# A conditioned residual block with a GRU on eight cores: wo on the block sums, gamma and beta spread by TensorE

## The chip, the cores and the metric

The kernel runs as one program on the eight cores of one Trainium2 chip. Cores 0, 2, 4 and 6 each take one row of the batch, the odd cores run the same program on zeros. The metric is the device time of the slowest core in microseconds (us). The kernel before takes 253.07 us (median of three runs, 252.88 to 255.54).

## What is computed

For each batch row there is x of 512 steps by 512 channels. Two layers follow each other.

The first takes the sums of x over eight blocks of 64 steps (`block_repr`, 8 x 512), makes keys from them, turns these into eight weights by a softmax and adds the weighted sum, projected, to every step:

```
block_repr = inputs.reshape(B, n_blocks, block_size, H).sum(axis=2)
keys = jnp.einsum('bnh,kh->bnk', block_repr, Wk)
keys = keys / rms * rms_weight
scores = jnp.einsum('bnh,h->bn', keys, q)
attn = jax.nn.softmax(scores, axis=-1)
attended = jnp.einsum('bn,bnh->bh', attn, block_repr)
proj = jnp.einsum('bsh,kh->bsk', attended, Wo)
x = inputs + proj
out = (x - mu) / jnp.sqrt(var + EPS) * ln_gamma + ln_beta
```

The result is added to x and gives x1. The second layer is a GRU over the 512 steps of x1, whose states are added to x1 for the output.

## The kernel before, in words

One `nc.Block` holds a hand-written program for each engine; semaphores order them. It has two stages.

**The opening.** SP issues the loads x (tiles 0 and 2), wk, wo, w_ih (4), w_hh (4). ScalarE's queue issues x tiles 1 and 3, the short rows q and rms_weight, the start state, the biases, and last beta and gamma, each spread from one row of DRAM to 128 partitions (L347, L348). TensorE runs products on a blank tile whose results nobody reads (`warm`, L679; `WARM` holds their counts), then 16 small products of x with a two-column selector (L688), which give the block sums transposed: column c of `brT` holds channels c*128 to c*128+127. VectorE copies them to SBUF (L483). Keys come from four products with wk (L695); ScalarE and VectorE take mean square and dot product (L354, L490) and a score (L493 to L499), TensorE brings the scores to all partitions (L702), VectorE and ScalarE make the exponentials (L502 to L360). VectorE then divides (L508, L510), weights the block sums (L512, L515) and widens the result to 128 equal columns (L517); four products with wo give the projection on all partitions at once (L710). GpSimd adds beta to x in the meantime (L288). VectorE adds x (L529), takes moments (L534, L537), normalizes (L546, L551); TensorE turns x1 (L719), ScalarE copies it out (L364).

**The GRU.** The sequence is solved in 12 sweeps over 8 items (two halves of time by four chunks of channels). The first sweep multiplies x1 by w_ih in fp32 (L762), five sweeps use fp16 states (L792), then one in between, four fine ones and a last one. The order of each engine's steps is written by hand as lags (`steps`). The first product of the first item waits for the first two turned tiles of x1 and for all of w_ih. After the last sweep TensorE turns the states, VectorE adds x1, SP stores.

A bank of PSUM that matters: `p_x[1]` is `p_z[2]`, `p_x[0]` is `p_z[3]`.

Of the kernel before, what the change touches and what calls it, by code (L numbers as in the profile page):

```python
# [40 lines left out]
WARM = (26, 4, 25, 18, 40, 28)  # L41
# [6 lines left out]
def cond_resid_gru(nc, x, h0, q, rms_w, wkT, woT, ln_g, ln_b, w_ih, w_hh, b_ih, b_hh, out):  # L48
# [11 lines left out]
    with ExitStack() as ctx:  # L60
        def sb(name, shape, dt=F32):
            return ctx.enter_context(nc.sbuf_tensor(name, shape, dt))
# [20 lines left out]
        wq_b = sb("wq_b", [SUM_BLOCKS, D])  # L83
        gamma_b = sb("gamma_b", [P, D])
# [16 lines left out]
        soft = sb("soft", [P, 4, SUM_BLOCKS])  # L101
        softs = sb("softs", [P, 4])
        wtd = sb("wtd", [P, C, SUM_BLOCKS])
        att = sb("att", [P, C])
        att_b = sb("att_b", [P, C, P])
# [30 lines left out]
        def halves(t):  # L136
# [22 lines left out]
        (wk_in, wo_in, wih_in, whh_in, rows_in, norm_in, bias_in, id_zero, id_made, consts, q_made, br_done,  # L159
         br_ready, keys_done, key_sq, key_dot, key_rms, key_inv, score_made, score_wide, score_out, score_sb,  # L160
         top_made, low_made, exp_made, den_inv, attn_made, weighted, att_made, att_wide, proj_done, xb_ready, whh_diff_ready, steps_far, far_ready, far_within,
# [6 lines left out]
            "wk_in wo_in wih_in whh_in rows_in norm_in bias_in id_zero id_made consts q_made br_done br_ready "  # L168
            "keys_done key_sq key_dot key_rms key_inv score_made score_wide score_out score_sb top_made low_made "
            "exp_made den_inv attn_made weighted att_made att_wide proj_done xb_ready whh_diff_ready steps_far far_ready far_within y_ready stats_ready "  # L170
            "mv_ready std_ready rstd_ready xg_ready x1_ready x1_turned x1T_ready starts brz_ready whh16_ready "
            "whh_low_ready at_mid_ready rn_done z_done z_ready seeded grz_ready r_ready gi16_ready base_high_ready base_low_ready "
            "ident16_made rhn_ready base_n_ready npre_ready n_ready add_ready h_ready d_ready "
            "moved_ready sq_ready still_ready still_sum still_read flag_ready out_turned out_ready out_stored "
            "warm_ready r_products r_grz r_rz r_rhn r_npre r_n r_add r_new r_moved r_sq r_still r_h r_sum r_read "
            "r_turned r_out r_stored").split()]
# [84 lines left out]
        with nc.Block() as block:  # L261

            @block.sync
            def _(sp):

                for n in range(0, N, 2):
                    sp.dma_start(x_sb[:, n, :], x[n * P:n * P + P, :]).then_inc(x_in[n], 16)
                sp.dma_start(wk_sb[:], wkT.rearrange("(c p) n -> p c n", p=P)).then_inc(wk_in, 16)
                sp.dma_start(wo_sb[:], woT.rearrange("(c p) n -> p c n", p=P)).then_inc(wo_in, 16)
                for c in range(C):  # L270
                    sp.dma_start(wih_sb[:, c, :], w_ih[c * P:c * P + P, :]).then_inc(wih_in, 16)
                for c in range(C):
# [66 lines left out]
            def _(act):  # L339
                for n in range(1, N, 2):  # L340
                    act.dma_start(x_sb[:, n, :], x[n * P:n * P + P, :]).then_inc(x_in[n], 16)
# [5 lines left out]
                act.dma_start(beta_b[:], ln_b.partition_broadcast(P)).then_inc(norm_in, 16)  # L347
                act.dma_start(gamma_b[:], ln_g.partition_broadcast(P)).then_inc(norm_in, 16)  # L348
# [3 lines left out]
                act.activation(root[:], eps_col[:], ACT.Sqrt)  # L352
                act.wait_ge(keys_done, 1)
# [6 lines left out]
                act.activation(soft[:, 2, :], soft[:, 1, :], ACT.Exp, accum_out=softs[:, 1:2]).then_inc(exp_made, 1)  # L360

# [107 lines left out]
            def _(dve):  # L469
# [15 lines left out]
                dve.tensor_tensor(wq_b[:], q_b[:], rw_b[:], ALU.mult).then_inc(q_made, 1)  # L485

# [22 lines left out]
                dve.wait_ge(den_inv, 1)  # L509
# [17 lines left out]
                dve.wait_ge(proj_done, 1)  # L527
                def summed(n):
                    dve.tensor_tensor(y[:, n, :], x_sb[:, n, :], p_x[1][:], ALU.add).then_inc(y_ready, 1)  # L529
# [9 lines left out]
                def normed(n):  # L539
# [3 lines left out]
                    dve.wait_ge(norm_in, 32)  # L543
# [129 lines left out]
            def _(pe):  # L673
# [24 lines left out]
                warm(WARM[2])  # L698
# [23 lines left out]
                def products(i):  # L722
# [9 lines left out]
                    if i == 2:  # L732

                        pe.wait_ge(x1T_ready, N)
                    if i >= RN_BANKS:

                        j = i - RN_BANKS
                        pe.wait_ge(n_ready, j + 1)
# [225 lines left out]
```

## Time and profile before

| | us |
|---|---|
| median of three runs | 253.07 |
| the profiled execution, as the metric | 254.74 |
| its longest core span (core 1) | 253.0 |
| its shortest core span (core 0) | 247.7 |
| start of the first w_ih product, core 0, core 1, core 3 | 36.08, 39.67, 41.29 |

The profiled execution is 1.7 us above the median. The page shows core 3; the answers of the trace are of core 1 unless a row's group names another. A line number is that of the kernel before. An instruction in fp32 on TensorE is recorded as two matmuls.

### The profile page before, as it was taken

The numbers are of one execution on the slowest core, as the hardware profiler recorded it, in microseconds if no ns is written. First come the engines' busy times: TensorE is split into PE (matmuls) and PEld (weight loads), VectorE is DVE, ScalarE is ACT, GpSimd is POOL, SyncE is SP. The second block draws the span as 40 slices with busy tenths as digits, with TensorE's granted clock in tenths as the row PEclk, the third lists the DMA queues.
The fourth block names the chain that finished last, engine by engine and source line by source line (L and its number), as shares of the span: only waits on it lengthen the run. The fifth ranks groups of instructions, "written<-read, shape, count | busy, mean of one in ns | idle before, by whom it ended". The sixth has DMA issues, their size and how long they took to land.

```text
span 252.9 us, 5369 instructions; the slowest of 8 cores (247.7 to 253.0 us)
## 1 busy us (share of the span) xinstructions
PE 237.7 (94%) x1809; PEld 196.8 (78%) x1809; DVE 188.4 (74%) x408; ACT 170.0 (67%) x500; POOL 122.3 (48%) x174
## 2 busy tenths in 40 slices
PE   7989596999999999999999999988999999999992
PEld 5816275888888888888888888876788888888781
DVE  0004569343777699999999997987888888888885
ACT  0205004444685887777777858897888888988982
POOL 1003300222322444444444427998777777777971
PEclk9659899999999999999999999999999999999998
DMA  6899991000000000000000000000000000000013
GB/s 135 227 223 287 325 326 65 3 0 0 0 4 0 0 0 3 5 1 3 0 0 3 1 3 1 3 0 0 4 1 3 0 4 1 3 0 0 3 44 124
DMA packets 4139, 11.39 MB, mean 45 GB/s; under 512 B 768, under 2 KB 768, under 8 KB 4112
## 3 DMA queue, kind: packets, MB, share of 16 engines
q1 hardware_dynamic: 3072, 9.96, 12.7%
q10 hardware_dynamic: 1040, 1.10, 2.4%
q8 instruction: 14, 0.23, 0.4%
q14 instruction: 13, 0.11, 0.1%
HBM read 10.01 MB, written 1.05 MB: 44 GB/s over the span
## 4 chain that ended last, share of the span: by engine, by line
PE 60%; DVE 13%; ACT 5%; issue 4%; POOL 3%; ACTq 0%; POOLq 0%; DVEq 0%
PE p_rn L792 23%; PE p_z L792 11%; PE p_rn L762 11%; PE p_z L762 5%; PE p_rn L781 3%; PE p_rn L783 3%; DVE p_rn L595 2%; DVE p_rn L604 2%; DVE h L626 2%; PE p_rn L774 1%; PE p_z L774 1%; ACT y L388 1%; DVE wih_sb L580 1%; DVE xb L649 1%; POOL d L319 1%
## 5 line engine op out<-in xcount | busy, mean ns | idle before, releaser
L309 POOL TENSOR_TENSOR add<-wo_sb,x_sb 128x256 f32<-128x256 f32 x96 | 69.7, 726 | 69.8 <-ACT x_sb L423 50.2
L792 PE MATMUL p_rn<-d,whh 128*128 128x256 f16 x320 | 56.0, 273 | 2.8 <-POOL d L319 2.8
L792 PE MATMUL p_rn<-h,whh 128*128 128x256 f16 x320 | 54.8, 273 | 0.0
L423 ACT ACTIVATE x_sb<-p_rn 128x256 f32<-128x256 f32 x96 | 36.8, 384 | 12.4 <-DVE p_rn L592 4.4
L792 PE MATMUL p_z<-d,whh 128*128 128x256 f16 x160 | 43.6, 273 | 0.0
L792 PE MATMUL p_z<-h,whh 128*128 128x256 f16 x160 | 43.6, 272 | 0.0
L392 ACT ACTIVATE wk_sb<-p_rn 128x256 f32<-128x256 f32 x80 | 30.8, 385 | 14.7 <-PE p_rn L792 14.2
L604 DVE TENSOR_TENSOR p_rn<-p_rn,gi 128x256 f32<-128x256 f32 x88 | 38.0, 432 | 2.8
L792 PEld LDWEIGHTS p_rn<-d,whh 128*128 128x128 f16 x320 | 29.5, 98 | 11.4 <-POOL d L319 8.1
L626 DVE TENSOR_TENSOR_SCAN h<-p_z,h,add 128x256 f16<-128x256 f32 x48 | 35.8, 746 | 0.1
L792 PEld LDWEIGHTS p_rn<-h,whh 128*128 128x128 f16 x320 | 31.0, 98 | 4.2 <-DVE h L626 0.3
L405 ACT ACTIVATE p_z<-p_z 128x256 f32<-128x256 f32 x80 | 32.1, 401 | 0.0
L626 DVE TENSOR_TENSOR_SCAN h_cur<-p_z,h_cur,add 128x256 f32<-128x256 f32 x40 | 29.7, 742 | 2.0 <-POOL add L309 2.0
L404 ACT ACTIVATE wo_sb<-p_z 128x256 f32<-128x256 f32 x80 | 31.0, 387 | 0.0
L762 PE MATMUL p_rn<-x1T,wih_sb 128*128 128x256 f32 x128 | 29.0, 380 | 0.7 <-ACT x1T L364 0.7
L762 PEld LDWEIGHTS p_rn<-x1T,wih_sb 128*128 128x128 f32 x128 | 24.2, 190 | 4.1 <-ACT x1T L364 0.9
L319 POOL TENSOR_TENSOR d<-h_cur,h 128x256 f16<-128x256 f32 x40 | 27.0, 674 | 0.6 <-DVE h_cur L626 0.5
L595 DVE SCALAR_TENSOR_TENSOR p_rn<-p_rn,bhh_sb,wk_sb 128x256 f32<-128x256 f32 x48 | 22.6, 472 | 2.5 <-ACT y L388 2.2
L598 DVE TENSOR_TENSOR p_rn<-p_rn,wk_sb 128x256 f32<-128x256 f32 x40 | 17.3, 431 | 9.7 <-ACT wk_sb L392 9.5
L293 POOL CAST gi_sb<-gi 128x512 f16<-128x512 f32 x8 | 4.9, 609 | 32.9 <-DVE gi L571 32.9
L679 PE MATMUL p_rn<-blank 128*128 128x256 f16 x141 | 18.8, 297 | 1.1 <-DVE blank L470 1.1
L781 PE MATMUL p_rn<-wih_sb,ident 128*128 128x256 f16 x80 | 19.6, 273 | 0.0
(133 smaller groups left out, 405.2 us busy)
## 6 DMA issues: line engine op xcount, KB each, us to landing
wih_sb<-w_ih SPq DMA_DIRECT2D x4, 768.0 KB, 22.9
whh_sb<-w_hh SPq DMA_DIRECT2D x4, 768.0 KB, 27.3
wk_sb<-wkT SPq DMA_DIRECT2D x1, 1024.0 KB, 11.9
wo_sb<-woT SPq DMA_DIRECT2D x1, 1024.0 KB, 20.8
out<-xb SPq DMA_DIRECT2D x4, 256.0 KB, 2.1
x_sb<-x ACTq DMA_DIRECT2D x2, 256.0 KB, 6.8
x_sb<-x SPq DMA_DIRECT2D x2, 256.0 KB, 6.6
beta_b<-ln_b ACTq DMA_DIRECT2D x1, 256.0 KB, 12.9
```

The source lines that it names most:

```text
L309: pool.tensor_tensor(add[:, i % SLOTS, :], zc[:, i % SLOTS, :], nt[:, i % SLOTS, :], ALU.mult).then_inc(add_ready, 1)
L319: pool.tensor_tensor(d16[(i // ITEMS + 1) % 2][:, chunk(i), cols], states_out(i)[:, chunk(i), cols], at_mid[:, chunk(i), cols], ALU.subtra ...
L392: act.activation(rs[:, i % SLOTS, :], products_r(i), ACT.Sigmoid).then_inc(r_ready, 1)
L404: act.activation(zc[:, i % SLOTS, :], pre, ACT.Sigmoid, scale=-1.0)
L405: act.activation(update(i), pre, ACT.Sigmoid).then_inc(z_ready, 1)
L423: act.activation(nt[:, i % SLOTS, :], products_n(i), ACT.Tanh).then_inc(n_ready, 1)
L595: dve.scalar_tensor_tensor(out=products_n(i), in0=products_n(i), scalar=b_n, in1=r, op0=ALU.add, op1=ALU.mult).then_inc(rhn_ready, 1)
L604: dve.tensor_tensor(products_n(i), products_n(i), gi[:, chunk(i), GATE_N, seg(i)], ALU.add).then_inc(npre_ready, 1)
L626: dve.tensor_tensor_scan(states[:, chunk(i), s.start + 1:s.stop + 1], update(i), add[:, i % SLOTS, :], states[:, chunk(i), s.start:s.start ...
L762: last = pe.matmul(places[g], wih_sb[:, h, columns(g)], x1T[:, h, s], start=(h == 0 and g != GATE_N), stop=(h == C - 1), skip_group_check= ...
L781: pe.matmul(places[g], ident16[:], base_high[:, c, KEPT[g], s], start=(g != GATE_N), stop=False, skip_group_check=True)
L792: last = pe.matmul(places[g], whh16[:, h, columns(g)], states_of(i, h)[:, h, s], start=False, stop=(n == C - 1), skip_group_check=True)
```

## The change

- **wo.** The values `block_repr x wo` (8 x 512) are made right behind the keys, four products whose stationary operand is `brT` (8 columns). ScalarE copies them to SBUF behind the exponential. The exponentials, not divided, are turned by TensorE into 8 rows of 128 equal columns, copied by VectorE, and one product of these with the values gives the projection times the denominator. The division is in the sum with x: L529 becomes a scalar_tensor_tensor with `softs[:, 2:3]`.
- **gamma and beta.** Each is loaded as one row; a product with a row of ones spreads it into a PSUM bank. VectorE adds beta to x from PSUM (four operations, between L485 and the wait for the keys), ScalarE copies gamma to SBUF. GpSimd's four additions go.
- **Loads.** All four tiles of x go through SP's queue. wk and wo are read so that each partition gets four rows of DRAM that follow each other (8 KB). So the block sums are taken with stationary operands that read every fourth channel of x.
- **Products on the blank tile.** The counts go from (26, 4, 25, 18, 40, 28) to (14, 8, 8, 1, 44, 28), one is put behind each small product of tiles 0 to 2 of x, and five behind each of the first two turns of x1. The 25 behind the keys are gone, the 8 of the third count stand behind the score product.

```diff
-WARM = (26, 4, 25, 18, 40, 28)
+WARM = (14, 8, 8, 1, 44, 28)
 # SP
-                for n in range(0, N, 2):
+                for n in range(N):
                     sp.dma_start(x_sb[:, n, :], x[n * P:n * P + P, :]).then_inc(x_in[n], 16)
-                sp.dma_start(wk_sb[:], wkT.rearrange("(c p) n -> p c n", p=P)).then_inc(wk_in, 16)
-                sp.dma_start(wo_sb[:], woT.rearrange("(c p) n -> p c n", p=P)).then_inc(wo_in, 16)
+                sp.dma_start(wk_sb[:], wkT.rearrange("(p c) n -> p c n", c=C)).then_inc(wk_in, 16)
+                sp.dma_start(wo_sb[:], woT.rearrange("(p c) n -> p c n", c=C)).then_inc(wo_in, 16)
 # GpSimd
-                pool.wait_ge(norm_in, 32)
-                for n in range(N):
-                    pool.wait_ge(x_in[n], 16)
-                    pool.tensor_tensor(xb[:, n, :], x_sb[:, n, :], beta_b[:], ALU.add).then_inc(xb_ready, 1)
 # ScalarE
-                for n in range(1, N, 2):
-                    act.dma_start(x_sb[:, n, :], x[n * P:n * P + P, :]).then_inc(x_in[n], 16)
+                act.dma_start(norm_rows[:, 0, :], ln_b.unsqueeze(0)).then_inc(norm_in, 16)
+                act.dma_start(norm_rows[:, 1, :], ln_g.unsqueeze(0)).then_inc(norm_in, 16)
 ...
-                act.dma_start(beta_b[:], ln_b.partition_broadcast(P)).then_inc(norm_in, 16)
-                act.dma_start(gamma_b[:], ln_g.partition_broadcast(P)).then_inc(norm_in, 16)
 ...
+                act.wait_ge(gamma_wide, 1)
+                act.copy(gamma_b[:], p_z[1][:]).then_inc(norm_in, 16)
                 act.wait_ge(keys_done, 1)
 ...
                 act.activation(soft[:, 2, :], soft[:, 1, :], ACT.Exp, accum_out=softs[:, 1:2]).then_inc(exp_made, 1)
+                act.wait_ge(values_done, 1)
+                act.copy(values[:], p_z[1][0:SUM_BLOCKS, :]).then_inc(values_out, 1)
 # VectorE
+                dve.wait_ge(beta_wide, 1)
+                for n in range(N):
+                    dve.wait_ge(x_in[n], 16)
+                    dve.tensor_tensor(xb[:, n, :], p_z[0][:], x_sb[:, n, :], ALU.add).then_inc(xb_ready, 1)
 ...
-                dve.tensor_scalar(soft[:, 3, :], soft[:, 2, :], softs[:, 2:3], None, ALU.mult).then_inc(attn_made, 1)
-                dve.wait_ge(attn_made, 1)
-                dve.tensor_tensor(wtd[:], brT[:], soft[:, 3:4, :].broadcast_to([P, C, SUM_BLOCKS]), ALU.mult
-                                  ).then_inc(weighted, 1)
-                dve.wait_ge(weighted, 1)
-                dve.tensor_reduce(att[:], wtd[:], AXX, ALU.add).then_inc(att_made, 1)
-                dve.wait_ge(att_made, 1)
-                dve.tensor_copy(att_b[:], att[:].unsqueeze(2).broadcast_to([P, C, P])).then_inc(att_wide, 1)
+                dve.wait_ge(exp_turned, 1)
+                dve.tensor_copy(exp_rows[:], p_x[0][0:SUM_BLOCKS, 128:128 + P]).then_inc(exp_ready, 1)
 ...
-                    dve.tensor_tensor(y[:, n, :], x_sb[:, n, :], p_x[1][:], ALU.add).then_inc(y_ready, 1)
+                    dve.scalar_tensor_tensor(out=y[:, n, :], in0=p_x[1][:], scalar=softs[:, 2:3], in1=x_sb[:, n, :],
+                                             op0=ALU.mult, op1=ALU.add).then_inc(y_ready, 1)
 # TensorE
-                        last = pe.matmul(p_x[0][:, col:col + PER], x_sb[:, n, c * P:c * P + P], sel[:],
-                                         start=True, stop=True)
+                        last = pe.matmul(p_x[0][:, col:col + PER], x_sb[:, n, c:D:C], sel[:], start=True, stop=True)
+                        if n < N - 1:
+                            warm(1)
                 last.then_inc(br_done, 1)
+                pe.wait_ge(norm_in, 32)
+                pe.matmul(p_z[0][:], ones_row[0:1, :], norm_rows[:, 0, :], start=True, stop=True).then_inc(beta_wide, 1)
+                pe.matmul(p_z[1][:], ones_row[0:1, :], norm_rows[:, 1, :], start=True, stop=True).then_inc(gamma_wide, 1)
                 warm(WARM[1])
 ...
                 last.then_inc(keys_done, 1)
-                warm(WARM[2])
+                pe.wait_ge(wo_in, 16)
+                pe.wait_ge(norm_in, 48)
+                for c in range(C):
+                    last = pe.matmul(p_z[1][0:SUM_BLOCKS, :], brT[:, c, :], wo_sb[:, c, :], start=(c == 0),
+                                     stop=(c == C - 1))
+                last.then_inc(values_done, 1)
 ...
+                warm(WARM[2])
+                pe.wait_ge(exp_made, 1)
+                pe.transpose(p_x[0][0:SUM_BLOCKS, 128:128 + P], soft[:, 2, :], ident[:]).then_inc(exp_turned, 1)
                 warm(WARM[3])
-                pe.wait_ge(att_wide, 1)
-                pe.wait_ge(wo_in, 16)
+                pe.wait_ge(values_out, 1)
+                pe.wait_ge(exp_ready, 1)
                 pe.wait_ge(key_dot, 1)
-                for c in range(C):
-                    last = pe.matmul(p_x[1][:], att_b[:, c, :], wo_sb[:, c, :], start=(c == 0), stop=(c == C - 1))
-                last.then_inc(proj_done, 1)
+                pe.matmul(p_x[1][:], exp_rows[:], values[:], start=True, stop=True).then_inc(proj_done, 1)
                 warm(WARM[4])
 ...
                 for n in range(N // SEGS):
                     turn_x1(n)
+                    warm(5)
```

## Rows read from the trace of the kernel before

**Rows 1.** Spans and mean granted clock of three cores.

```profile
core 0: 247.7 us, clock 0.983
core 1: 253.0 us, clock 0.970
core 3: 252.9 us, clock 0.969
```

**Rows 2.** The page's 40 slices of 6.3 us (core 3): TensorE clock, GB/s.

```profile
PEclk9659899999999999999999999999999999999998
...
GB/s 135 227 223 287 325 326 65 3 0 0 0 4 0 0 0 3 5 1 3 0 0 3 1 3 1 3 0 0 4 1 3 0 4 1 3 0 0 3 44 124
```

**Rows 3.** Timeline of core 1, opening: start, duration, instruction, idle before and releaser.

```profile
0.74 0.87 SPq L267 DMA_DIRECT2D x_sb<-x  x2
1.06 5.34 PE L679 MATMUL p_rn<-blank 128*128 128x256 f16 x26 [1.06 <-DVE blank L470]
6.24 4.04 PE L688 MATMUL p_z<-sel,x_sb 128*128 128x2 f32 x32
13.36 4.95 PE L695 MATMUL p_z<-wk_sb,brT 128*8 128x512 f32 x8 [2.20 <-DMA wk_sb<-wkT]
```

**Rows 4.** Timeline of core 1, from the keys to the first w_ih product.

```profile
18.34 0.59 ACT L354 ACTIVATE add<-p_z 8x512 f32<-8x512 f32 x1 [10.39 <-PE p_z L695]
21.07 0.38 PE L702 MATMUL p_z<-ident,score_b 8*128 8x8 f32 x2
21.49 0.17 DVE L502 COPY soft<-p_z 128x8 f32<-128x8 f32 x1 [1.07 <-PE p_z L702]
22.27 0.19 ACT L360 ACTIVATION_READ_ACCUMULATOR soft<-soft 128x1 f32 x1
22.62 5.16 POOL L288 TENSOR_TENSOR xb<-x_sb,beta_b 128x512 f32<-128x512 f32 x4 [21.15 <-DMA gamma_b<-ln_g]
25.44 1.20 DVE L517 COPY att_b<-att 128x512 f32<-128x512 f32 x1
26.69 5.21 PE L710 MATMUL p_z<-wo_sb,att_b 128*128 128x512 f32 x8 [3.17 <-DVE att_b L517]
31.74 4.53 PE L679 MATMUL p_rn<-blank 128*128 128x256 f16 x40
31.94 1.28 DVE L529 TENSOR_TENSOR y<-x_sb,p_z 128x512 f32<-128x512 f32 x2 [3.70 <-PE p_z L710]
36.69 0.74 DVE L546 SCALAR_TENSOR_TENSOR y<-y,mv,gamma_b 128x512 f32<-128x512 f32 x1
38.34 0.66 PE L719 MATMUL p_z<-ident,x 128*128 128x128 f32 x4 [0.85 <-DVE x L551]
39.67 5.41 PE L762 MATMUL p_rn<-x1T,wih_sb 128*128 128x256 f32 x16 [0.67 <-ACT x1T L364]
```

**Rows 5.** Timeline of core 0: the same products where the clock differs.

```profile
11.71 6.38 PE L695 MATMUL p_z<-wk_sb,brT 128*8 128x512 f32 x8 [1.24 <-DMA wk_sb<-wkT]
24.61 3.70 PE L710 MATMUL p_z<-wo_sb,att_b 128*128 128x512 f32 x8 [0.82 <-DVE att_b L517]
```

**Rows 6.** Timeline of core 3, the core whose opening ends last.

```profile
28.12 5.40 PE L710 MATMUL p_z<-wo_sb,att_b 128*128 128x512 f32 x8 [3.02 <-DVE att_b L517]
41.29 3.72 PE L762 MATMUL p_rn<-x1T,wih_sb 128*128 128x256 f32 x16 [0.68 <-ACT x1T L364]
```

**Rows 7.** Windows of core 1: stretch, length, five engines, granted clock, DMA share, GB/s.

```profile
14.00:16.00 2.00, 2.00 (x4) 0.40 (x3) 0.00 (x0) 0.00 (x0) 0.00 (x0) 0.50 0.83 92
40.00:42.00 2.00, 2.00 (x6) 1.64 (x5) 1.53 (x6) 1.58 (x2) 0.00 (x0) 0.50 0.03 12
```

**Rows 8.** DMA issues of core 1: KB each, median us to landing; the last is L271's minimum, median, maximum.

```profile
wk_sb<-wkT SPq DMA_DIRECT2D x1, 1024.0 KB, 11.6
wo_sb<-woT SPq DMA_DIRECT2D x1, 1024.0 KB, 20.4
DMA to landing us min/median/max: 21.8/24.3/27.4
```

More of the change, by code:

```diff
@@ L83, in cond_resid_gru @@
         wq_b = sb("wq_b", [SUM_BLOCKS, D])
+        norm_rows = sb("norm_rows", [1, 2, D])
         gamma_b = sb("gamma_b", [P, D])
@@ L100, in cond_resid_gru @@
         score_b = sb("score_b", [SUM_BLOCKS, P])
-        soft = sb("soft", [P, 4, SUM_BLOCKS])
+        soft = sb("soft", [P, 3, SUM_BLOCKS])
         softs = sb("softs", [P, 4])
-        wtd = sb("wtd", [P, C, SUM_BLOCKS])
-        att = sb("att", [P, C])
-        att_b = sb("att_b", [P, C, P])
+        exp_rows = sb("exp_rows", [SUM_BLOCKS, P])
+        values = sb("values", [SUM_BLOCKS, D])
         y = sb("y", [P, N, D])
@@ L157, in cond_resid_gru @@
         out_banks = [p_z[1], p_z[2], p_rn[0], p_rn[1]]
-        (wk_in, wo_in, wih_in, whh_in, rows_in, norm_in, bias_in, id_zero, id_made, consts, q_made, br_done,
+        (wk_in, wo_in, wih_in, whh_in, rows_in, norm_in, bias_in, id_zero, id_made, consts, q_made, beta_wide, gamma_wide, br_done,
          br_ready, keys_done, key_sq, key_dot, key_rms, key_inv, score_made, score_wide, score_out, score_sb,
-         top_made, low_made, exp_made, den_inv, attn_made, weighted, att_made, att_wide, proj_done, xb_ready, whh_diff_ready, steps_far, far_ready, far_within,
+         top_made, low_made, exp_made, den_inv, exp_turned, exp_ready, values_done, values_out, proj_done, xb_ready, whh_diff_ready, steps_far, far_ready, far_within,
          y_ready, stats_ready, mv_ready, std_ready, rstd_ready, xg_ready, x1_ready, x1_turned, x1T_ready, starts,
@@ L167, in cond_resid_gru @@
          r_moved, r_sq, r_still, r_h, r_sum, r_read, r_turned, r_out, r_stored) = [sem(n) for n in (
[L168 to L176, printed above, removed]
+            "wk_in wo_in wih_in whh_in rows_in norm_in bias_in id_zero id_made consts q_made beta_wide gamma_wide "
+            "br_done br_ready keys_done key_sq key_dot key_rms key_inv score_made score_wide score_out score_sb "
+            "top_made low_made exp_made den_inv exp_turned exp_ready values_done values_out proj_done xb_ready "
+            "whh_diff_ready steps_far far_ready far_within y_ready stats_ready mv_ready std_ready rstd_ready "
+            "xg_ready x1_ready x1_turned x1T_ready starts brz_ready whh16_ready whh_low_ready at_mid_ready "
+            "rn_done z_done z_ready seeded grz_ready r_ready gi16_ready base_high_ready base_low_ready "
+            "ident16_made rhn_ready base_n_ready npre_ready n_ready add_ready h_ready d_ready moved_ready "
+            "sq_ready still_ready still_sum still_read flag_ready out_turned out_ready out_stored warm_ready "
+            "r_products r_grz r_rz r_rhn r_npre r_n r_add r_new r_moved r_sq r_still r_h r_sum r_read r_turned "
+            "r_out r_stored").split()]
         x_in = [sem(f"x_in{n}") for n in range(N)]
@@ L508, in _ @@
                 dve.reciprocal(softs[:, 2:3], softs[:, 1:2]).then_inc(den_inv, 1)
-                dve.wait_ge(den_inv, 1)
-                dve.tensor_scalar(soft[:, 3, :], soft[:, 2, :], softs[:, 2:3], None, ALU.mult).then_inc(attn_made, 1)
-                dve.wait_ge(attn_made, 1)
-                dve.tensor_tensor(wtd[:], brT[:], soft[:, 3:4, :].broadcast_to([P, C, SUM_BLOCKS]), ALU.mult
-                                  ).then_inc(weighted, 1)
-                dve.wait_ge(weighted, 1)
-                dve.tensor_reduce(att[:], wtd[:], AXX, ALU.add).then_inc(att_made, 1)
-                dve.wait_ge(att_made, 1)
-                dve.tensor_copy(att_b[:], att[:].unsqueeze(2).broadcast_to([P, C, P])).then_inc(att_wide, 1)
+                dve.wait_ge(exp_turned, 1)
+                dve.tensor_copy(exp_rows[:], p_x[0][0:SUM_BLOCKS, 128:128 + P]).then_inc(exp_ready, 1)
                 dve.wait_ge(bias_in, 48)
@@ L527, in _ @@
                 dve.wait_ge(proj_done, 1)
+                dve.wait_ge(den_inv, 1)
                 def summed(n):
-                    dve.tensor_tensor(y[:, n, :], x_sb[:, n, :], p_x[1][:], ALU.add).then_inc(y_ready, 1)
+                    dve.scalar_tensor_tensor(out=y[:, n, :], in0=p_x[1][:], scalar=softs[:, 2:3], in1=x_sb[:, n, :],
+                                             op0=ALU.mult, op1=ALU.add).then_inc(y_ready, 1)
                 def moments(n):
@@ L542, in normed @@
                     dve.reciprocal(std[:, 1, n:n + 2], std[:, 0, n:n + 2]).then_inc(rstd_ready, 1)
-                    dve.wait_ge(norm_in, 32)
+                    dve.wait_ge(norm_in, 48)
                     dve.wait_ge(mv_ready, n + 2)
@@ L734, in products @@
                         pe.wait_ge(x1T_ready, N)
+                    if i == 0:
+                        pe.wait_ge(xb_ready, N)
+                    if i == 1:
+                        pe.wait_ge(values_out, 1)
                     if i >= RN_BANKS:
```

## The prediction

> **What bounds the kernel now.** I read the spans of all cores first [rows 1]: 5.3 us lie between the shortest and the longest, and the mean clock goes with it. The change touches only the opening, up to the first w_ih product, so the next question is how the end hangs on that product. From its start to the end core 0 takes 247.7 - 36.08 = 211.6 us and core 3 252.9 - 41.29 = 211.6 us [rows 1, 6]; core 1 takes 253.0 - 39.67 = 213.3 us, and there the first 16 records last 5.41 us where core 3's last 3.72 [rows 4, 6], with a granted clock of 0.50, the lower level of 1.2 GHz [rows 7]. So the span is the start of L762 plus 211.6 us, plus 1.7 us where the clock is low at that moment: each us saved in the opening is saved at the end, and the rest of the kernel need not be costed.
>
> The timeline of the opening is the second view. The reader is to see one chain: x lands, 32 small records (6.24 to 10.28), wk lands, keys (13.36 to 18.31) [rows 3], a score, the exponential done at 22.46, then three VectorE operations of about 1.2 us that overlap GpSimd's additions of beta (22.62 to 27.78), the wo products 26.69 to 31.90, sum, moments, norm, turns, and L762 at 39.67 [rows 4].
>
> **The change, part by part, on core 1.**
>
> *x, blank products and spreads.* Before, 26 blank products end at 6.4 us; the 14 end at 1.06 + 14 x 5.34/26 = 3.9 us [rows 3], so TensorE is free earlier and x decides, at 4 to 6.5 us, as nothing waited for x at 6.24. I take 5.0. The 32 records cost 4.04 us. The twelve blanks among them cost 0.11 us each at full clock (4.53/40 [rows 4]) to 0.21 at half (5.34/26 [rows 3]): 1.4 to 2.5 us. Block sums are then done at 10.4 to 11.5, about as before. New behind them are two spreads, four records of 512 columns in fp32. Such a record costs 0.46 us at full clock (3.70/8) and 0.80 at mostly half clock (6.38/8) [rows 5]: 1.8 to 3.2 us. Eight blanks add 0.9 to 1.7. The keys can start at 13.1 to 16.4. The other bound is wk's landing, 13.3 before (1.7 + 11.6 [rows 8]). With x's second half in front of it on SP's queue, two more issues of 0.4 us each (0.87/2 [rows 3]) delay it; larger rows help: the slices that move 2 KB rows show 223 to 227 GB/s, those that move w_ih's 6 KB rows 325 [rows 2]. I take 11.5 to 13.5, so TensorE and not wk sets the start of the keys, near 14.2.
>
> The row shows 2 KB rows a third slower. The Trainium skill ("DMA: Bandwidth & Descriptors", Specifications) puts line rate at descriptors from 512 B up, by which wk and wo would land no sooner than before. That would move wk by 1 to 2 us and the sum by nothing, as TensorE is later than either.
>
> The keys themselves take 4.95 us now, the larger part at 0.50 [rows 3, 7]. With TensorE kept at work on 256 and 512 columns from about 5 us, I take 4.1, between 3.70 and 4.95. End of the keys: 18.3, as before: **no gain and no loss ahead of the keys**, from -2 (all at full clock) to +4 us (all at half: 16.4 + 6.4 = 22.8).
>
> *beta on VectorE.* Four sums from PSUM at 0.64 us (1.28/2 [rows 4]) are 2.6 us, between the spread at about 12 and the end of the keys at 18.3: hidden. Were that cover gone they would delay the score by what sticks out, 2.6 at most. ScalarE's copy of gamma (a 512-element operation, 0.6 us) lies there too.
>
> *Values.* Eight records behind the keys take 3.70 us at full clock [rows 5] and the score product now stands behind them. It started at 21.07 before, 2.8 us after the keys and behind 25 blanks that ended just then; now at 18.3 + 3.7 = 22.0. **Loss 0.9 us** (up to 3.6 at half clock). wo landed at 22.5 (2.1 + 20.4 [rows 8]); it must now be there at 18.3. Gamma's and beta's 512 KB no longer travel beside it, and 1 MB at 325 GB/s behind wk at 13 is 16.2. Should it land only at 19.5, the loss grows by 1.2.
>
> *From the score to the projection.* Score product to the end of the exponential: 22.46 - 21.07 = 1.4 us, unchanged, so 23.4. Eight blanks behind the score (0.9 us) fit into that. Then a turn of 128 x 8 (like L702, 0.38), a copy of one small tile (0.17 as L502), and one fp32 product, two records, 0.9 us, with three hand-overs of 0.1 to 0.2 us: 2.0 us. ScalarE's copy of the values (8 x 512, 0.59 as L354) ends 0.65 us behind the exponential, ahead of the copied turn: hidden. Projection done at 25.4, against 31.90. Gone are the three 1.2 us operations, whose length came from GpSimd (its additions go) and 5.21 us of wo products. **Net gain 6.5 us**, the 0.9 included.
>
> *Sum, norm, turns.* From the projection to L762: 39.67 - 31.90 = 7.8 us. Three sums with the scalar, at most 0.74 each (L546) instead of 0.64: **+0.3**. The 44 blanks take 5.0 us, the first turn came 4.9 us after the projection: even, at full clock; at half they would take 9.4 and cost 4.4. Five blanks (0.57 us) fit the 0.85 us gap ahead of the second turn and the 0.67 us ahead of L762 [rows 4]. They should keep the clock: **1.7 us on core 1**, nothing on core 3, which had it.
>
> w_ih must be there. It landed last at 4.6 + 27.4 = 32.0 us [rows 8], and L762 now starts at about 33.5. It also comes sooner, as its 3 MB take 9.5 us at 325 GB/s behind wo's 16 to 18: 26 to 28. w_hh is read first some 15 us into the sweep; covered.
>
> *Sum.* Core 1: 6.5 - 0.3 + 1.7 = 7.9 us. Core 3 has the same wo products, wait and 5.40 us [rows 6], so 6.2, minus nothing more. Core 3 becomes the longest at 252.9 - 6.2 = 246.7, unless its first 16 us improve: with x0 alone first on a queue and more columns on TensorE I give it 1 us. Slowest core: -7.1 us. The profiled execution took 254.74, so 247.6 by it; the median stands 1.7 lower, and 253.07 - 7.1 = **246.0 us**.
>
> **Rivals.**
>
> *The opening ahead of the keys grows.* Spreads and blanks at half clock put the keys' end at 20.5 to 22.8 on the worst core: gain 3 to 4.5, time 248.5 to 250.5. For it: the lower level holds in slice 3 of the page (0.5 on core 3) and at 14 to 16 us on core 1, although TensorE was busy 2.00 of 2.00 us [rows 2, 7]. Against: the 32 two-column products came ahead of it, and the blanks now stand among them.
>
> *All fits.* Full clock from the x products on, wk at 11.5: keys end at 16.3, gain 9 to 10, time 243 to 244.
>
> *Slower: the strided stationary operand.* The block sums now load x with a step of four fp32, that is 16 bytes; no row of this trace has such a load. Now 32 records pass at 0.126 us each. The range: no change (a step costs nothing) to four times, if each element costs what a packed group of four does: 16.2 us instead of 4.0, L688 ends at 22, the gain of 7.1 turns into a loss of 5, time 258. It decides from 0.35 us a record. I take no change, the nearest row being L688's own; a doubling would cost 4 us and lands in the first rival.
> The Trainium skill states a rule of this kind ("SBUF — State Buffer", Door 1: The DMA port swizzle): lines of 16 bytes, with a penalty for each access that goes to a new line; by it every fp32 element of this load is on a new line.
>
> *It does nothing.* If w_ih lands at the old times, L762 starts at 32 at the earliest, which is before 33.5: no case for more than 1 us. The cause would have to be a new wait not in the list; I leave it 2 in 100.
>
> **Chances and range.** Forecast (244 to 248.5) 0.62; growth ahead of the keys 0.20; all fits 0.11; strided load at three to four times 0.05; nothing 0.02. A measurement of this kernel can tell 1%, 2.5 us: faster is below 250.5, which takes the first and third and 0.16 of the second: 0.89. Within 1%: 0.04 + 0.02 + 0.01 = 0.07. Slower: 0.04. The range reaches up to 249.6 into the growth case and down to 242.6: 242.6 to 249.6.
>
> **What would show it.** Right: L762 starts 6 to 8 us sooner on each core and the rest is 211.6 us; the projection is done some 7 us behind the keys (13.6 before); operations of VectorE behind the exponential last 0.2 us, no longer 1.2; the granted clock is 1.00 at L762 on all cores. Wrong: L695 starts after 15 us or at 0.50; records of L688 over 0.2 us apart; the idle time ahead of the values ends in wo's DMA; or the 44 blanks end after the first tile of x1 is ready.

## The result

The changed kernel takes 250.87 us (median of four runs, 250.71 to 251.39) against 253.23 us before (median of four): ratio 0.987, interval 0.983 to 0.991. That is 2.4 us faster where 7.1 were forecast (253.07 to 246.0), and it lies outside the range of 242.6 to 249.6. A kernel that keeps the wo part and the spreads, but reads x in packed order (128 neighbouring channels) and orders its opening otherwise, took 247.96 us (below). Two of the ten runs of wo_alone below were in a slower state of the chip, with the cores of one die longer at a lower clock, and are left out of its median.

The spans after of three cores, to be read beside [rows 1]; columns are the span and the mean granted clock:

```profile
core 0: 248.5 us, clock 1.000
core 1: 247.9 us, clock 0.979
core 6: 249.1 us, clock 0.968
```

(The clock is recorded from its first change on; what lies ahead counts as full in the mean. Core 0's 1.000 hides an opening at 1.2 GHz: its four records of spreads take 3.8 us, as core 6's do at 0.50.) The spread over the cores has shrunk from 5.3 to 1.2 us: the slow cores gained up to 5 us, core 0, the fastest before, lost 0.8. The timeline of core 6 of the changed kernel, the slowest, to be read beside [rows 3, 4]: start, duration, instruction, idle before and releaser.

```profile
1.06 3.17 PE L677 MATMUL p_rn<-blank 128*128 128x256 f16 x14 [1.06 <-DVE blank L469]
...
9.92 1.87 PE L686 MATMUL p_z<-sel,x_sb 128*128 128x2 f32 x8
11.71 2.07 PE L691 MATMUL p_z<-norm_rows,ones_row 1*128 1x512 f32 x2
...
13.58 1.91 PE L692 MATMUL p_z<-norm_rows,ones_row 1*128 1x512 f32 x2
13.82 2.48 DVE L488 TENSOR_TENSOR xb<-p_z,x_sb 128x512 f32<-128x512 f32 x4 [1.22 <-PE p_z L691]
15.43 1.89 PE L677 MATMUL p_rn<-blank 128*128 128x256 f16 x8
...
17.24 5.60 PE L697 MATMUL p_z<-wk_sb,brT 128*8 128x512 f32 x8
...
22.68 3.60 PE L704 MATMUL p_z<-wo_sb,brT 128*8 128x512 f32 x8
...
26.21 0.38 PE L710 MATMUL p_z<-ident,score_b 8*128 8x8 f32 x2
...
27.64 0.27 PE L714 MATMUL p_z<-ident,soft 128*8 128x128 f32 x1
...
28.34 1.09 PE L719 MATMUL p_z<-values,exp_rows 8*128 8x512 f32 x2 [0.31 <-ACT values L359]
29.36 4.98 PE L677 MATMUL p_rn<-blank 128*128 128x256 f16 x44
...
37.42 3.69 PE L774 MATMUL p_rn<-x1T,wih_sb 128*128 128x256 f32 x16 [0.18 <-issue]
```

From the end of the keys on, all is within 0.5 us of the forecast: the projection ends at 29.4, 6.6 us behind the keys (7.1 were forecast, 13.6 before), the first w_ih product starts 8.0 us later, and its 16 records take 3.69 us. The rest of the span is 249.1 - 37.4 = 211.7 us. The gain is lost ahead of the end of the keys: they start at 17.24 and end at 22.8, where 14.2 and 18.3 were forecast and 13.4 and 18.3 were measured before on core 1. No row waits for a DMA there; TensorE is busy throughout, and from 7.7 to 21.3 us its clock is at 1.2 GHz. Windows of core 6: stretch, length, five engines, granted clock, DMA share, GB/s:

```profile
6.00:8.00 2.00, 2.00 (x14) 2.00 (x14) 0.00 (x0) 0.00 (x0) 0.00 (x0) 0.91 0.90 257
12.00:14.00 2.00, 2.00 (x3) 0.88 (x3) 0.78 (x3) 0.00 (x0) 0.00 (x0) 0.50 0.93 279
18.00:20.00 2.00, 2.00 (x4) 0.41 (x3) 0.00 (x0) 0.00 (x0) 0.00 (x0) 0.50 1.05 381
```

The loads are no limit any more. On the page after, wo lands 13.2 us behind its issue (20.4 on core 1 before [rows 8]). The last w_ih is issued at 6.8 us on core 6 and lands at most 18.8 us later, at 25.6; it is read at 37.4:

```profile
wih_sb<-w_ih SPq DMA_DIRECT2D x4, 768.0 KB, 16.1
...
wk_sb<-wkT SPq DMA_DIRECT2D x1, 1024.0 KB, 10.8
wo_sb<-woT SPq DMA_DIRECT2D x1, 1024.0 KB, 13.2
```

### The profile page after: what moved, and what is told of

It reads as the page before. It is cut to its first block, busy times and chain, and to the rows that moved or that the text cites. A ratio compares the mean times of both kernels' runs of the same rounds, so it can differ in the third digit from the quotient of the medians.

```text
span 249.1 us, 5353 instructions; the slowest of 8 cores (247.9 to 249.1 us)
## 1 busy us (share of the span) xinstructions
PE 239.3 (96%) x1800; PEld 196.5 (79%) x1800; DVE 187.6 (75%) x409; ACT 171.1 (69%) x502; POOL 117.6 (47%) x170
## 4 chain that ended last, share of the span: by engine, by line
PE 61%; DVE 13%; ACT 5%; issue 4%; POOL 3%; ACTq 0%; POOLq 0%; DVEq 0%
PE p_rn L804 24%; PE p_z L804 11%; PE p_rn L774 11%; PE p_z L774 6%; PE p_rn L795 3%; PE p_rn L793 3%; DVE p_rn L593 2%; DVE p_rn L602 2%; DVE h L624 2%; PE p_rn L786 1%; PE p_z L786 1%; ACT y L387 1%; DVE wih_sb L578 1%; POOL d L316 1%; DVE xb L647 1%
## 5 line engine op out<-in xcount | busy, mean ns | idle before, releaser
L422 ACT ACTIVATE x_sb<-p_rn 128x256 f32<-128x256 f32 x96 | 36.8, 383 | 12.3 <-DVE p_rn L590 4.4
L804 PEld LDWEIGHTS p_rn<-d,whh 128*128 128x128 f16 x320 | 29.5, 98 | 11.5 <-POOL d L316 8.2
L677 PE MATMUL p_rn<-blank 128*128 128x256 f16 x125 | 19.7, 302 | 1.1 <-DVE blank L469 1.1
L677 PEld LDWEIGHTS p_rn<-blank 128*128 128x128 f16 x125 | 15.4, 126 | 5.4 <-issue 2.3
## 6 DMA issues: line engine op xcount, KB each, us to landing
wih_sb<-w_ih SPq DMA_DIRECT2D x4, 768.0 KB, 16.1
whh_sb<-w_hh SPq DMA_DIRECT2D x4, 768.0 KB, 22.1
wo_sb<-woT SPq DMA_DIRECT2D x1, 1024.0 KB, 13.2
```

The source lines that it names most:

```text
L422: act.activation(nt[:, i % SLOTS, :], products_n(i), ACT.Tanh).then_inc(n_ready, 1)
L677: pe.matmul(place[:, 0:L], blank[:, 0:P], blank[:], start=True, stop=True)
L804: last = pe.matmul(places[g], whh16[:, h, columns(g)], states_of(i, h)[:, h, s], start=False, stop=(n == C - 1), skip_group_check=True)
```

## The experiments

All times are medians. The changed kernel was not run again beside these experiments, which ran on four chips, and blanks_26, run on two of them, differs by 0.4 us. A difference of less than 1 us from the changed kernel is therefore taken as shown only where the traces show it too. In every profile the span minus the start of the first w_ih product is 211.5 to 211.8 us on each core, but for one core of wo_alone (213.4) and those named under no_turn_blanks, so a profile's opening can be read alone. The loads meant here are TensorE's loads of its stationary operand (PEld), which in the changed kernel read x with a step of four fp32. The two theories at the start are that these strided loads set the pace of the sums (A), or that blanks and clock do (B).

**x_packed.** Channels of the sums and rows of wk, wo as before the change.

```diff
-x_sb[:, n, c:D:C], sel[:]
+x_sb[:, n, c * P:c * P + P], sel[:]
-wkT.rearrange("(p c) n -> p c n", c=C)   # and woT
+wkT.rearrange("(c p) n -> p c n", p=P)
```

> The changed kernel with the channels of the block sums back in packed order: L686 loads 128 neighbouring fp32 again, wk and wo are read in 2 KB rows again. Theory A (the strided load sets the pace): after, 32 records last 7.8 us, 0.245 us each, and that at either clock; packed they pass at 0.126 (full) to 0.16 (half), so with the 12 blanks among them the sums end at 9.5 to 10.5 instead of 11.8, the keys start 1.5 to 2.5 us sooner, and the time falls by 1.5 to 2.5 us from 250.9, to about 248.9. Theory B (the clock and the blanks set the pace, the stride costs nothing): sums still end at 11.8, no change of the time. 2 KB rows may bring wk back to 13.3 us, which is ahead of either.

250.05 us, 0.8 less than the change. The sums ended at 9.8 to 11.5 us, not at 11.8 to 12.2. The loads of L686, core 6 of the changed kernel (first) and core 0 here (second; durations in ns, minimum, median, maximum):

```profile
L686 PEld LDWEIGHTS p_z<-sel,x_sb x32: 307/329/338, 3.8 to 11.4; 128*128 128x128 f32 x32
```

```profile
L686 PEld LDWEIGHTS p_z<-sel,x_sb x32: 186/190/338, 3.8 to 9.8; 128*128 128x128 f32 x32
```

With the step all loads take about 0.33 us; packed they take 0.19 at the upper clock and 0.33 at the lower. So A holds only where the clock is high, and here it is high for 3.4 us of the sums on four cores (4.9 to 8.3 us on core 0) and not at all on the other four. On the four cores where it is high, TensorE overtakes the loads of x and waits for them, 0.5 us on cores 0 and 7, 1.1 on core 6 and 1.5 on core 3, the slowest:

```profile
7.68 0.59 PE L686 MATMUL p_z<-sel,x_sb 128*128 128x2 f32 x2 [1.50 <-DMA x_sb<-x]
```

**no_fill.** The 12 blanks among the sums gone.

```diff
-                        if n < N - 1:
-                            warm(1)
```

> The changed kernel without the 12 blank products between the products of tiles 0 to 2 of x. Theory A (strided loads set the pace, blanks run beside them): the sums end at 11.8 as now, time 250.9 within 0.5 us. Theory B (blanks cost their own time, 0.11 to 0.27 us each): sums end at 8.6 to 10.4 and the time falls by 1.4 to 3.2 us.

250.64 us, and the sums take 7.45 to 7.9 us, against 7.8 to 8.1 with the blanks. Twelve blanks beside the strided loads cost 0.3 us, and they do not hold the clock up either: with them and without, four cores have the upper clock early and lose it at 7.3 to 8.6 us, and four show no rise before 19 us.

**no_eight.** `WARM` (14, 0, 8, 1, 44, 28).

> The changed kernel without the eight blanks ahead of the keys. If they only stand in the way: the keys start at 15.5 instead of 17.2 and the time falls by 1.7 us to 249.1. If they are what raises the clock in the keys: the keys start sooner but more of their records last 0.85 us, and the time falls by 0.5 us or less.

250.21 us, 0.7 less. The keys start at 15.4 to 16.5, 1.8 us sooner, and take up to 6.4 us (5.6 on core 6 after): between the two cases, nearer the second. The clock rises at 18.1 to 21.8 us, with the blanks at 18.9 to 21.4, so of 1.8 us saved ahead of the keys more than half is lost again to keys at 1.2 GHz.

**wo_alone.** Kernel before, with the wo part only.

```diff
 # TensorE, behind the keys
+                pe.wait_ge(wo_in, 16)
+                for c in range(C):
+                    last = pe.matmul(p_z[1][0:SUM_BLOCKS, :], brT[:, c, :], wo_sb[:, c, :], ...)
...
-WARM = (26, 4, 25, 18, 40, 28)
+WARM = (26, 4, 8, 1, 44, 28)
```

> The kernel before with only the wo part: values behind the keys, one product from the exponentials, division in the sum, 44 blanks behind the projection. x on two queues, packed, gamma and beta loaded spread, GpSimd adds beta, no blanks in the turns. Theory A (the wo part gains what was forecast, 6.5 us less 0.3, and the rest of the change gives back 3 to 4 ahead of the keys): about 247, faster than the whole change. Theory B (the wo part was over-priced, about 2.4 us is all there is): 250.5 to 251.

252.15 us (eight runs, 250.38 to 254.12). Both theories miss. A row of core 5 shows why: the values now wait for wo, which the kernel before needed only at 25.4 us on this core.

```profile
22.83 5.30 PE L697 MATMUL p_z<-wo_sb,brT 128*8 128x512 f32 x8 [2.52 <-DMA wo_sb<-woT]
```

On core 3, where wo lands by 18.7 us, the span is 245.2. So the wo part needs wo to land sooner. The larger rows are not what does most of it: x_packed has 2 KB rows, and on its page wo lands 13.9 us behind its issue, on wo_alone's 20.7:

```profile
wo_sb<-woT SPq DMA_DIRECT2D x1, 1024.0 KB, 13.9
```

```profile
wo_sb<-woT SPq DMA_DIRECT2D x1, 1024.0 KB, 20.7
```

What is left is that gamma and beta are loaded as single rows, or that x goes through one queue; no run parts these two.

**wo_undone.** The changed kernel with the old path behind the exponential.

```diff
+                dve.tensor_scalar(soft[:, 3, :], soft[:, 2, :], softs[:, 2:3], None, ALU.mult)
...
+                dve.tensor_tensor(wtd[:], brT[:], ...)
...
+                dve.tensor_reduce(att[:], wtd[:], AXX, ALU.add).then_inc(att_made, 1)
...
+                dve.tensor_copy(att_b[:], ...)
...
+                for c in range(C):
+                    last = pe.matmul(p_x[1][:], att_b[:, c, :], wo_sb[:, c, :], ...)
```

> The changed kernel with the wo part alone undone: division, weighting, widening and four products of 128 columns behind the exponential, the plain sum; 22 and 14 blanks where the values and the turn stood. If the wo part is worth what was forecast (6.5 us between the end of the keys and the projection): 257. If GpSimd's additions and the lower clock had made most of the 13.6 us between the keys and the projection: VectorE's operations last 0.2 us now and the four products 3.7, keys to projection 9.5 to 10 instead of 6.6 us, and the time is 253.5 to 254.5.

253.30 us: the wo part is worth 2.4 us, and the traces agree: keys to projection take 9.0 us on core 0, 6.6 on core 6 with the change. The rows show VectorE without GpSimd's additions beside it, to be read against the 1.20 us of L517 in [rows 4]:

```profile
27.25 0.23 DVE L512 TENSOR_SCALAR soft<-soft,softs 128x8 f32<-128x8 f32 x1
...
27.97 0.43 DVE L519 COPY att_b<-att 128x512 f32<-128x512 f32 x1
...
28.45 3.70 PE L716 MATMUL p_z<-wo_sb,att_b 128*128 128x512 f32 x8 [0.80 <-DVE att_b L519]
```

So of the 7.0 us gained between keys and projection (13.6 to 6.6), 4.6 come from taking beta off GpSimd and from the clock, 2.4 from the new order of the sums.

**no_turn_blanks.** `warm(5)` behind the first two turns gone.

> The changed kernel without the five blanks behind each of the first two turns of x1. If they keep the clock up: on two to four of the eight cores the granted clock is 0.50 in a stretch that holds the first w_ih products, the rest of the span behind the first of them is 213.3 instead of 211.6 us there, and the slowest core, so the time, rises by 0 to 1.7 us, to 251 to 252.5. If the shorter opening alone keeps the clock (44 blanks end just ahead of the first turn): no core shows 213.3 and the time stays at 250.9.

252.19 us, 1.3 more. On cores 1, 4, 5 and 6 the rest of the span is 213.2 to 213.3 us. Core 5's windows show the fall, under the first w_ih products:

```profile
36.00:38.00 2.00, 1.26 (x6) 0.97 (x7) 2.00 (x5) 0.59 (x1) 0.00 (x0) 0.80 0.01 4
38.00:40.00 2.00, 2.00 (x6) 1.64 (x5) 1.55 (x5) 1.58 (x2) 0.00 (x0) 0.50 0.00 0
```

This term of the forecast stands as it was put, 1.7 us on the cores it meets.

The next runs ask for the cause ahead of the keys: lower clock (C) or amount of work (D).

**spread_first.** Packed, spreads ahead of the sums, no blanks among them, `WARM` (14, 4, 8, 1, 44, 28).

> The changed kernel in packed order (2 KB rows), with the two spreads ahead of the sums, where they take the place of blanks, no blanks among the products of x, four ahead of the keys. Theory C (what is lost ahead of the keys is lost at TensorE's lower clock, since too few columns run from 4 to 12 us): spreads run from about 4 to 7.5 us with the 14 blanks ahead of them, so the clock is at its upper level during the sums, which take 4 to 4.5 us and end at 11.5 to 12; the keys wait for wk at 12.8 to 13.5 and end at 18 to 19 instead of 22.9; time 247 or less. Theory D (the amount of work ahead of the keys decides, not its order or the clock): sums end at 13.5 to 14, keys end at 20.5 to 21.5, time 249 to 249.5.

249.66 us. On three cores the sums end where C says, at 11.7 to 12.1 us (spans 243.6 to 245.1), though they take 5.3 to 5.8 us and not 4 to 4.5. Five did worse than D: their clock did not rise before 19 us, and the sums took 7.0 us, ending at 15. So packed records at 1.2 GHz pass at 0.22 us each (core 0):

```profile
8.08 6.99 PE L689 MATMUL p_z<-sel,x_sb 128*128 128x2 f32 x32
```

TensorE had been busy from 1 to 8 us on these five, first with blanks, then with spreads. That raised a new question: do products with one row keep the clock down?

**blanks_26.** Packed, no blanks among the sums, `WARM` (26, 0, 8, 1, 44, 28).

> The changed kernel in packed order, with 26 blanks ahead of the sums as before, none among them and none ahead of the keys; the spreads stay between sums and keys. Theory C: sums start at 6.4 and run at the upper clock, ending at 10.3 as in the kernel before; spreads end at 12.2 to 14, keys start then and end at 18 to 19.5; time 247 to 248. Theory D: sums end near 11.6 to 12.4, keys end at 20 to 21, time 248.5 to 249.5.

248.61 us; once more beside the later runs:

> blanks_26 once more, unchanged, on the chip of the other three, for the comparison: 248.3 to 249.1 as before.

248.99 us. The sums end at 9.1 to 10.4 (10.3 to 11.2 in the second), keys start at 12.3 to 14.9 and end at 18.5 to 20.9. Theory C holds for the sums, but the times lie above its 247 to 248: in the keys the clock is still low until 17 to 20 us. It is 1.9 to 2.3 us faster than the change, with the same wo part and the same spreads.

**strided_26.** blanks_26 with every fourth channel and 8 KB rows.

> The changed kernel (every fourth channel, 8 KB rows) with 26 blanks ahead of the sums, none among them, none ahead of the keys: the kernel blanks_26 but for the order of the channels and the rows. Theory A2 (a load with a step of four fp32 takes as long at the upper clock as at the lower): sums start at 6.4 and take 7 to 7.8 us instead of 3.8 to 4.3, the keys start near 17 instead of 14 and the time is 2.5 to 3.5 us above blanks_26, 251 to 252. If the step costs nothing at the upper clock: sums end at 10.4 and the time is that of blanks_26, 248.6.

252.02 us, 3.0 more than blanks_26 beside it. Core 0 has the upper clock from 4.1 to 11.0 us, and yet (first row; blanks_26, core 0, in the second fence):

```profile
5.39 7.52 PE L686 MATMUL p_z<-sel,x_sb 128*128 128x2 f32 x32
```

```profile
6.58 3.80 PE L686 MATMUL p_z<-sel,x_sb 128*128 128x2 f32 x32
```

The step costs 3.7 us when the clock is high. When it is low it costs about 0.5 us (7.5 us against spread_first's 7.0), as packed records are nearly as slow there.

**gamma_late.** blanks_26 with gamma's spread behind the score, into `p_z[4]`, for the eight blanks.

```diff
-                warm(WARM[2])
+                pe.matmul(p_z[4][:], ones_row[0:1, :], norm_rows[:, 1, :], ...).then_inc(gamma_wide, 1)
                 pe.wait_ge(exp_made, 1)
```

> blanks_26 with gamma's spread moved from ahead of the keys to behind the score product, in place of the eight blanks there, into another bank, and its copy behind that of the values. Its two records cost 1.7 us ahead of the keys at the lower clock and about 0.9 at the upper one, beside the softmax. Theory: keys start at the later of 12.3 and wk's landing (12.5 to 13.3), 0.8 to 1.5 us sooner, nothing else moves, time 0.8 to 1.5 us below blanks_26. Rival (the clock rises at the same moment, so keys that start sooner run longer at the lower clock, as without the eight blanks): 0.3 to 0.6 us.

249.65 us, two runs at 248.3 to 248.4 and two at 250.9. Neither theory had this: on cores 0, 2, 4 and 5 the clock falls at 24 to 27 us, and the 44 blanks behind the projection become the bound. Core 4:

```profile
27.77 7.76 PE L677 MATMUL p_rn<-blank 128*128 128x256 f16 x44
```

**gamma_late_blanks.** The same, with `warm(4)` behind the spread.

> gamma_late with four blanks behind gamma's spread. In gamma_late the clock fell at 24 to 27 us on four of eight cores, under the 44 blanks, which then ended 2.4 us later, in two of four runs. If the missing blanks were the cause: the clock falls on none or one core, and all runs take what the two good ones did, 248.0 to 248.6. If the one-row products are the cause: it falls on two to four cores again, and runs at 250 to 251 remain.

249.99 us; in the profiled run (247.68) no core falls, but four of six runs took 249.9 to 250.8, as the second case has it. Those four were not profiled, but in each of them one or two cores have a mean clock of 0.964, as three of the four cores that fell in gamma_late have, and in the other two runs none is below 0.974. So the four blanks help, and are not enough.

**spread_128.** spread_first with the spreads over 128 rows.

```diff
-        norm_rows = sb("norm_rows", [1, 2, D])
+        norm_rows = sb("norm_rows", [P, 2, D])   # zero but for row 0
-ones_row[0:1, :], norm_rows[:, 0, :]
+ones_sq[:], norm_rows[:, 0, :]
```

> spread_first with the rows of beta and gamma in a tile of 128 partitions that is zero elsewhere, and a 128 x 128 tile of ones: the spreads take as many columns and records, but use all 128 rows. In spread_first the granted clock never rose before 19 us on five of eight cores, although TensorE had been busy from 1 to 8 us. Theory R (one-row products are what kept it low): the clock is at its upper level during the sums on at least seven cores, sums take 4 to 5.5 us, the slowest core starts its keys at 13 to 14 instead of 15.9, time 1.5 to 2.5 us below spread_first's 249.7. Theory S (rows in use do not matter, the start of the clock's windows does): again four or five cores without it, no change beyond 0.7 us.

253.03 us, inconclusive: the rows were issued at 2.1 us, behind the zeroing, and the spreads started at 6.6 to 8.5 instead of 4.2 to 4.5, with TensorE idle ahead of them. The clock rose at 9.5 to 12.1 us on five cores and not before 22 us on three.

**rows128_26.** The same in blanks_26, with the two rows loaded behind the biases, so that the sums cover the load.

> blanks_26 with the spreads made over 128 rows (the rows of beta and gamma in a tile that is zero elsewhere, 128 x 128 ones), loaded behind the biases, so that they land while the sums run. Theory R (products of one row do not raise the clock, products of 128 rows do): the same 3.8 us of spreads at 10.3 to 14.0 raise the granted clock to its upper level by 14 to 17 us on most cores instead of 17 to 20; keys end at 18 to 19.5 instead of 19 to 21; time 0.5 to 1.5 us below blanks_26's 248.6 to 249.0. Theory S (rows in use do not matter): clock and keys as in blanks_26, time within 0.5 us of it.

248.20 us, 0.4 to 0.8 less than blanks_26. The spreads have the same length, and the clock rises at 15.2 to 16.7 us on seven cores (17.9 on one), where in blanks_26 it rose at 16.7 to 20.2. Two cores whose keys start alike, windows at 16 to 18 us, core 4 of rows128_26 and then core 4 of the second blanks_26:

```profile
16.00:18.00 2.00, 2.00 (x6) 0.42 (x5) 0.00 (x0) 0.00 (x0) 0.00 (x0) 0.98 1.00 341
```

```profile
16.00:18.00 2.00, 2.00 (x4) 0.34 (x3) 0.00 (x0) 0.00 (x0) 0.00 (x0) 0.50 1.00 337
```

Their rows of the keys, in the same order:

```profile
13.84 4.70 PE L700 MATMUL p_z<-wk_sb,brT 128*8 128x512 f32 x8
```

```profile
14.25 5.47 PE L695 MATMUL p_z<-wk_sb,brT 128*8 128x512 f32 x8
```

Two cores whose clock fell at the same moment, 9.2 us, say the same: it is back by 16.0 us on core 7 of rows128_26 and at 19.4 on core 5 of the first blanks_26:

```profile
8.00:10.00 2.00, 1.93 (x15) 1.84 (x14) 0.00 (x0) 0.00 (x0) 0.00 (x0) 0.80 1.07 338
16.00:18.00 2.00, 2.00 (x6) 0.44 (x5) 0.00 (x0) 0.00 (x0) 0.00 (x0) 1.00 1.05 350
```

```profile
8.00:10.00 2.00, 2.00 (x17) 2.00 (x16) 0.00 (x0) 0.00 (x0) 0.00 (x0) 0.79 0.98 252
16.00:18.00 2.00, 2.00 (x3) 0.27 (x2) 0.00 (x0) 0.00 (x0) 0.00 (x0) 0.50 1.06 347
```

Where it falls at 7.6 to 9.6 us, it is back by 15.2 to 16.1 us on six of seven cores of rows128_26 (17.9 on the seventh), and at 18.1 to 19.9 on all nine such cores of the two profiles of blanks_26. For the clock this bears out theory R; the time alone, 0.4 to 0.8 us, lies between the two. The gain is held down by three cores on which TensorE waits 1.2 to 1.5 us for x (sums end at 12.2 to 13.1).

**rows128_gamma_late.** Both of the last ideas.

> Both: spreads over 128 rows, gamma's behind the score product with four blanks behind it. Keys start with wk at 12.3 to 14.5. Theory R: gamma's spread keeps the clock beside the softmax, so no core loses it at 24 us; time 247.0 to 248.2, the fastest of all. Theory S: as gamma_late_blanks, whatever that gives.

247.96 us (247.5 to 249.39), ratio to before 0.975 (0.969 to 0.981), the fastest median, though within the scatter of rows128_26. No core lost its clock beside the softmax in the profile, and in all four runs no core's mean clock is below 0.974, where gamma_late_blanks had 0.964 in four runs of six. That supports theory R once more.

## Why the prediction was wrong

**Right.** That the end hangs on the first w_ih product with 211.6 us behind it; that TensorE and not wk sets the start of the keys; 1.4 us from score to exponential; then 2.0 us to the projection (1.8 measured); the turns' blanks and their 1.7 us; that w_ih and wo land in time; that the values cost the score little: 3.4 us from the end of the keys to the score product, 2.8 before, so 0.6 where 0.9 were forecast.

**The step that failed is the first**, "no gain and no loss ahead of the keys". On core 6, term by term: the sums took 7.8 us, 4.0 to 11.8, where 5.4 to 6.5 were forecast from 5.0 on (x landed 1 us sooner, or the end would be 12.8); the two spreads 3.7 us, forecast 1.8 to 3.2; eight blanks 1.8, forecast 0.9 to 1.7; keys 5.6, forecast 4.1 of 3.7 to 4.95. Each is over the upper end of its range, and the keys end 4.5 us later than forecast. The text had started them at 14.2 in a range of 13.1 to 16.4, less than its middle. The terms are not independent. The lower clock from 7.7 to 21.3 us lies under spreads, blanks and keys. The sums have a cause of their own, the step in the load, which the text had put at nothing for want of a row: with it 32 records take 7.5 us at either clock (strided_26, no_fill). The lower clock alone would have done nearly as much harm, as 32 packed records take 7.0 us there (spread_first). The 1 us that core 3 was given for a better first stretch did not come either: its keys ended at 22.1 us, 19.9 before. The first rival, growth ahead of the keys, described this outcome, though with 248.5 to 250.5 us it ends just short of the 250.87, and had only 0.20. Two of the signs of being wrong came true, the keys after 15 us at 0.50 and the records of L688 over 0.2 us apart.

Why the clock was low, as far as the runs show it. The forecast took it that TensorE, "kept at work", keeps its clock. The 12 blanks did not keep it, and cost 0.3 us where 1.4 to 2.5 were forecast (no_fill). The 26 blanks ahead of the sums, cut to 14, had given the sums of the kernel before their 4.04 us (with 26 again, the sums of blanks_26 take 3.7 to 5.1); with 14 and x at 4.0 us the clock stands high for a part of the sums at most, and on four of eight cores of the changed kernel no rise is recorded before 19 us. Spreads of one row raised it later than spreads of 128 rows did (rows128_26 against blanks_26). Why rows in use should matter, the runs do not show.

**The strided load.** Its rival had the place right; its price of four times was wrong, its price of a doubling, 4 us, nearly right. The step costs a factor of two at the upper clock, 0.235 us a record against 0.119 (strided_26 against blanks_26, 3.7 us of the sums and 3.0 of the time), and little at the lower (0.235 against spread_first's 0.218). In the changed kernel the two causes hide each other: undoing the step alone gives 0.8 us, and 26 blanks with the step kept lose 1.1 (252.0). Both undone, they give 2. The Trainium skill's rule ("SBUF — State Buffer", Door 1: The DMA port swizzle), that an access to each new line of 16 bytes is penalized, agrees in kind with strided_26's 7.52 us against 3.80, both for the most part at the upper clock. At the lower clock the trace shows next to none of that penalty.

**The basis.** The sum was made against cores 1 and 3 of an execution that stood 1.7 us above the median. Between the two profiled executions the slowest core went from 253.0 to 249.1 us, 3.9 us; the medians differ by 2.4. I took the 1.7 us off the level and not off the gain, though core 1's own 1.7 us under L762, which the sum counted as gained, may be absent from the median execution. No other execution of the kernel before was read core by core here, so how the 1.5 us of difference divide stays open. The level of 253.07 was itself low: 46 further runs of the kernel before, made beside the experiments, took 252.3 to 256.8 us, with a median of 254.4. The 254.74 of the profiled execution was thus nearer the usual, and the gain may be up to 1 us more than 2.4. From that level the same sum gives 254.4 - 7.1 = 247.3, and its range would have ended at 250.9, just above what was measured; that would have been luck, as the step ahead of the keys would be as wrong.

**Rows and rates.** The prediction read the rates before as showing that 2 KB rows move a third slower. That reading was wrong. The page of the changed kernel, GB/s in 40 slices, shows 294 to 351 in slices 2 to 5, where the kernel before had 227 and 223 in slices 2 and 3 [rows 2]; but x_packed, whose wk and wo are back in 2 KB rows (second), shows 247 to 362:

```profile
GB/s 146 294 321 351 341 74 0 3 0 0 1 3 0 0 3 0 5 1 0 3 3 0 1 3 1 3 0 0 4 1 3 0 4 1 0 3 3 0 43 128
```

```profile
GB/s 155 247 362 339 338 90 0 3 0 0 1 3 0 0 3 0 5 1 0 3 0 3 1 3 1 3 0 0 4 1 3 0 4 1 0 3 3 0 45 127
```

From issue to landing, as the mean over all cores, wo takes 18.5 us in the kernel before and 18.4 in wo_alone, 13.5 in the nine profiles with 2 KB rows and single rows of gamma and beta, and 12.6 in the six with 8 KB rows. So the 8 KB rows, for which the strided load was accepted, bring about 0.8 us, and 5 come from the rest of the change: gamma and beta as single rows, or x on one queue, which no run parts. The figure of the Trainium skill ("DMA: Bandwidth & Descriptors", Specifications), line rate from 512 B, is nearer to this than the third that the prediction read.

## What to carry to other kernels

Price a stretch of products at both clock levels, and take the lower for all of its terms together, or the upper for all, rather than a middle for each. A layout chosen for the loads can cost more where it is read: look at who reads it with a step, and see first how much of the slow loads is due to row size; here it was 0.8 us of 5.8. When an edit moves a consumer ahead (wo here), look first at when its operand lands.

## What the runs showed of the hardware

- A stationary operand of 128 fp32 with a step of 16 bytes loads in 0.33 us at either clock; packed, in 0.19 us at 2.4 GHz and 0.33 at 1.2 GHz (x_packed, core 0).
- Being busy does not keep TensorE's clock. It fell at 7.3 to 8.6 us under two-column products that kept the engine 100% busy, blanks among them or not. After one-row products of 512 columns it rose at 16.7 to 20.2 us, after 128-row products of as many columns and the same duration at 15.2 to 17.9 (blanks_26, rows128_26).
- VectorE's copy to 128 x 512 took 1.20 us beside GpSimd's additions and 0.43 us without them (wo_undone).
- wk and wo in 2 KB rows moved at up to 362 GB/s (x_packed), where 8 KB rows showed up to 351 (the changed kernel), once gamma and beta were no longer loaded spread and x went through one queue.
- Five blanks of 0.11 us behind each of two turns, in gaps that cost nothing, kept the clock for the 1.7 us of products behind them on four of eight cores (no_turn_blanks).
